# In each turn of the first part, the scores for the maximum move behind the turn's other products

## The chip, the core and the metric

The kernel runs on one core of a Trainium2 chip. The metric is the device time of one execution in microseconds. A core has engines with a queue of instructions each: TensorE (PE, with its weight loads as PEld), VectorE (DVE), ScalarE (ACT), GpSimd (POOL) and SyncE (SP), which issues the DMAs. An engine works off its own queue in order, and the queues wait for one another by semaphores.

## What is computed

The reference is a stack of four gated pairs of attention and feed-forward on x of 4 batches x 512 tokens x 256, with a context of 4 x 1024 x 256. The part that the change touches is the attention of layers 0, 1 and 3 (16 heads of 16; layer 1 with a mask):

```
scores = jnp.einsum('bhqd,bhkd->bhqk', q, k) / scale
attn = jax.nn.softmax(scores, axis=-1)
ctx = jnp.einsum('bhqk,bhkd->bhqd', attn, v)
```

The feed-forwards of layers 0, 1, 2 and the one-head attention of layer 2 lie in the same part of the kernel. The feed-forward of layer 3 (six layers of window attention and a GELU feed-forward) is the last part.

## The kernel before

`build` runs `first_part` and then `last_part`. In the first part the softmax takes two kinds of scores. **M** (L478 on PE) computes the scores of 128 queries against 1024 keys into two PSUM banks, two matmuls of 512 columns, and VectorE reduces them to the maximum of each query (L709; L706 with the mask in layer 1). The 16 maxima of a group of four heads are transposed (**sh**, L488 on PE, L721 on DVE) and sent by a DMA as two more rows of the stacked operands, so that **E** (L496 on PE) computes the scores transposed and less their maximum, again into two banks, and ScalarE takes their exponential (L911). In layer 1 each of E's two matmuls is followed by one that adds the mask (L509). **PV** (L511) multiplies the exponentials with the values, **T** (L912 on ACT, L731 on DVE) takes the sums out and **R** (L737, four pieces on DVE) their reciprocals.

The order is written out by hand. `first_order` (L132) is a list of turns, and a part of a stage is put into a turn. A unit is a layer and a batch; there are 12 units of 64 turns. In unit n, M of number i stands in turn 64n + i and E of number i in turn 64n + i + 20 (`LAG`, L125), so from turn 20 to 767 each turn has one M and one E. PV stands in every second turn, the odd ones. All else is spread over the turns: the projections of the next unit (pj, va), the output projection (wp, wo), norms (ln0 on POOL, ln1 on PE and DVE, ls on ACT and POOL, ln2 and ln3 on PE, DVE and POOL), feed-forwards (f0a, gl, f0p, f0b; qa, qb, qc, q1, m1, m2; r2, k2, r3) and layer 2 (ep, s2p, s2, t2, v2).

Within a turn the parts stand in the order in which they were put. Since E was put 20 steps of the loop earlier than the M of the same turn, E stands first. In turns 20 to 63 of a unit M comes right behind E, and PV and the other products behind M. In turns 0 to 19 of a unit, E, PV, T and R come from the unit before and were put earlier, so the order is E, PV, M, and other products of the unit come behind M. Every engine walks the same list and issues its share of each part.

Three pairs of PSUM banks (0, 2, 4) take M and E in turn: `two = plan(order, (0, 2, 4), ...)` at L392 gives them out in the order of the list, and `left(two, ...)` makes PE wait until the pair has been read. M and E alternate, so M of a turn takes the pair that E of the turn before left (it waits for that exponential), and E of a turn takes the pair that M of two turns before left (it waits for that reduction). The layer 2 attention holds one of the three pairs for 20 turns in units 6 to 9. Banks 6 and 7 (`one`, L389) hold everything else; one of them is nearly always held by PV's sums.

Of the kernel before, what the change touches and what calls it, by code (L numbers as in the profile page):

```python
# [131 lines left out]
def first_order():  # L132


    turn = {}
# [8 lines left out]
    for n, (L, b) in enumerate(UNITS):  # L144
# [4 lines left out]
        for g in range(G4):  # L149
            t = 64 * n + 16 * g  # L150
# [74 lines left out]
    def last_norm(b, at):  # L225
        put(at[0], ("kp", b))
        norm(0, ("n", b), at[1:6])
        put(at[6], ("cp", b))
# [40 lines left out]
        last_norm(b, [t + x for x in (0, 2, 4, 5, 8, 10, 12)])  # L269
    last_norm(2, [end - 20 + x for x in range(7)])  # L270
    last_norm(3, [end + 40] * 7)
    return Order(p for t in sorted(turn) for p in turn[t])


def first_part(nc, a, at, s):
# [3 lines left out]
    X, gates, vec, sm, psum, tokens = at.X, at.gates, at.vec, at.sm, at.psum, at.tokens  # L279
    ident, ident_b, ones_mean = at.ident, at.ident_b, at.ones_mean  # L280
    order = first_order()
    S_ = {name: s(name) for name in (
        "ln0_pool ln1_pe ln1_dve gl_act f0a_dve fr_pool ln1_act ln1_pool ln2_pe ln2_dve ln2_pool ln3_pe ln3_dve pj_pe pj_f pj_act pj_pool pk_act pk_pool va_pe va_dve mc_act M_pe M_dve sha_dve "
# [1694 lines left out]
```

How the kernel before makes its waits and increments, by code:

```python
    def wait_ge(self, sem, value):  # L105
        if self.met.get(sem.name, 0) < value:
            self.engine.wait_ge(sem, value)
            self.met[sem.name] = value
# [12 lines left out]
    def join(self):  # L121
        self.waits.wait_ge(self.sem, self.n)
# [283 lines left out]
        def left(got, key, waits):  # L406
            before = got[key][1]
            if before:
                waits.wait_ge(S_[before[0]], before[1])
# [25 lines left out]
        def tensor_program():  # L436
            for stage, u in order.walk():
                if stage == "ln1":
                    PE.wait_ge(S_["ln0_pool"], at_("ln0", u))
                    left(one, ("ln1", u), PE)
                    tensor.matmul(bank(("ln1", u)), ones_mean[:, :], buf(("ln", u, 0)), start=True, stop=True).then_inc(S_["ln1_pe"], 1)
                elif stage == "ln2":
                    PE.wait_ge(S_["ln1_pool"], at_("ls", u))
                    left(one, ("ln2", u), PE)
                    for tt in range(QT):
                        ins = tensor.matmul(bank(("ln2", u))[:, tt:tt + 1], buf(("ln", u, 0))[:, tt * P:(tt + 1) * P], ones_mean[:, 0:1],
                                            start=True, stop=True)
                    ins.then_inc(S_["ln2_pe"], 1)
                elif stage == "ln3":
                    PE.wait_ge(S_["ln2_pool"], at_("ln2", u))
                    left(one, ("ln3", u), PE)
                    for tt in range(QT):
                        y = ln_stats[:, 1, tt:tt + 1]
```

## Time and profile before

| what | value |
|---|---|
| median of 3 runs | 5087.83 us (5087.26 to 5096.34) |
| the profiled execution's own time | 5102.8 us |
| its span, first to last instruction | 5101.5 us |
| PE busy | 4797.3 us, 94% of the span |
| DVE, ACT, POOL busy | 3351.4, 3207.4, 2482.6 us |
| mean granted TensorE clock | 0.98 |

In the trace, the first E starts at 86.00 us, the last at about 2182 us, and the last part's matmuls (L1404) begin at 2229 us. A row of the timeline gives the start, the duration, the engine, the line and the tiles of an instruction or of several equal ones, and in brackets the idle time of the engine before it with the instruction that ended it. Ends of matmuls are modelled; starts are not, so distances here are taken from start to start. Turns are found by counting: the k-th pair of L485 is the M of turn k, the k-th of L506 the E of turn k + 20.

### The profile page before, as it was taken

The numbers are of one execution on the slowest core, as the hardware profiler recorded it, in microseconds if no ns is written. First come the engines' busy times: TensorE is split into PE (matmuls) and PEld (weight loads), VectorE is DVE, ScalarE is ACT, GpSimd is POOL, SyncE is SP. The second block draws the span as 40 slices with busy tenths as digits, with TensorE's granted clock in tenths as the row PEclk, the third lists the DMA queues.
The fourth block names the chain that finished last, engine by engine and source line by source line (L and its number), as shares of the span: only waits on it lengthen the run. The fifth ranks groups of instructions, "written<-read, shape, count | busy, mean of one in ns | idle before, by whom it ended". The sixth has DMA issues, their size and how long they took to land.

```text
span 5101.5 us, 92455 instructions
## 1 busy us (share of the span) xinstructions
PE 4797.3 (94%) x35412; PEld 3025.0 (59%) x35480; DVE 3351.4 (66%) x6364; ACT 3207.4 (63%) x6722; POOL 2482.6 (49%) x2370
## 2 busy tenths in 40 slices
PE   6999999998989899969999999999999999999998
PEld 2233333343434343248878777777777787777776
DVE  4766666757475667757666766666666666666764
ACT  3566665545445456558777777777767677777762
POOL 3212220212112122158777767677767777776762
PEclk8999999999999999989999999999999999999998
DMA  5232322322232223110000000000000000000000
GB/s 125 54 54 56 65 59 53 64 51 50 57 58 42 46 50 66 27 44 29 14 20 23 22 20 20 18 26 18 20 20 27 18 25 18 20 22 16 26 21 21
DMA packets 125162, 188.98 MB, mean 37 GB/s; under 512 B 18896, under 2 KB 67664, under 8 KB 124496
## 3 DMA queue, kind: packets, MB, share of 16 engines
q1 hardware_dynamic: 124720, 183.06, 16.2%
q8 instruction: 281, 4.60, 0.4%
q14 instruction: 161, 1.32, 0.1%
HBM read 150.09 MB, written 32.51 MB: 36 GB/s over the span
## 4 chain that ended last, share of the span: by engine, by line
PE 67%; DVE 11%; ACT 8%; POOL 7%; issue 5%; DMA 1%; SPq 0%; another core or an unknown queue 0%; DVEq 0%; ACTq 0%; POOLq 0%
PE psum L1357 16%; PE psum L1404 10%; PE psum L520 5%; PE psum L506 5%; PE psum L485 4%; PE psum L1412 3%; PE psum L1445 3%; PE psum L1436 2%; PE psum L467 2%; DVE maxes L709 2%; POOL stats L1736 2%; PE psum L1427 2%; PE psum L475 1%; PE psum L509 1%; ACT probs L911 1%
## 5 line engine op out<-in xcount | busy, mean ns | idle before, releaser
L911 ACT ACTIVATE probs<-psum 128x1024 f32<-128x1024 f32 x768 | 778.7, 1022 | 730.9 <-PE psum L506 433.2
L709 DVE TENSOR_REDUCE maxes<-psum 128x1 f32<-128x1024 f32 x512 | 615.9, 1212 | 324.5 <-PE psum L485 321.4
L1736 POOL TENSOR_TENSOR stats<-stats,minus_half 128x8 f32<-128x8 f32 x384 | 652.4, 1699 | 32.0
L1542 DVE TENSOR_TENSOR lwork<-psum,rotary 128x512 f32<-128x512 f32 x384 | 264.2, 688 | 512.2 <-PE psum L1404 445.6
L1732 POOL TENSOR_TENSOR lwork<-lwork 128x512 f32<-128x512 f32 x384 | 494.7, 1288 | 202.4 <-DVE lwork L1544 202.1
L1676 ACT ACTIVATE lprobs<-psum,small_stats,stats 128x128 f32<-128x128 f32 x1536 | 582.5, 475 | 12.2 <-DVE small_stats L1560 11.3
L1404 PE MATMUL psum<-wqkv_hi,xs_hi 128*128 128x512 f32 (+1 forms) x1536 | 554.4, 361 | 33.1 <-POOL xs_lo L1723 16.5
L506 PE MATMUL psum<-stack 98*128 98x512 bf16 x1536 | 508.8, 387 | 33.7 <-DVE maxes L709 17.5
L485 PE MATMUL psum<-stack 96*128 96x512 bf16 x1536 | 470.2, 389 | 55.9 <-ACT probs L911 45.2
L1404 PE MATMUL psum<-wqkv_hi,xs_lo 128*128 128x512 f32 (+1 forms) x1536 | 519.7, 338 | 0.0
L1404 PE MATMUL psum<-wqkv_lo,xs_hi 128*128 128x512 f32 (+1 forms) x1536 | 519.3, 338 | 0.0
L706 DVE CUSTOM_DVE_ANT_0 psum<-psum,mask_by_query 128x1024 f32<-128x1024 f32 x256 | 314.0, 1230 | 235.0 <-PE psum L485 233.8
L1649 ACT ACTIVATE vals<-psum 128x256 f32<-128x256 f32 x384 | 153.2, 399 | 449.7 <-PE psum L1404 447.6
L520 PE MATMUL psum<-probs,values 128*32 128x512 f32 x3072 | 419.3, 618 | 1.3 <-ACT probs L911 0.6
L506 PEld LDWEIGHTS psum<-stack 98*128 98x128 bf16 x1536 | 140.8, 101 | 366.7 <-issue 214.1
L1404 PEld LDWEIGHTS psum<-wqkv_hi,xs_hi 128*128 128x128 f32 x1536 | 291.2, 190 | 96.2 <-issue 33.3
L485 PEld LDWEIGHTS psum<-stack 96*128 96x128 bf16 x1536 | 135.4, 99 | 331.9 <-ACT probs L911 105.3
L1404 PEld LDWEIGHTS psum<-wqkv_lo,xs_hi 128*128 128x128 f32 x1536 | 291.6, 190 | 42.1 <-issue 5.3
L1657 ACT ACTIVATE lwork<-psum 128x512 f32<-128x512 f32 x384 | 225.6, 588 | 136.8 <-DVE lwork L1544 134.6
L1404 PEld LDWEIGHTS psum<-wqkv_hi,xs_lo 128*128 128x128 f32 x1536 | 290.5, 189 | 33.3
L1059 POOL TENSOR_TENSOR attn<-attn,sums 128x512 f32<-128x512 f32 x48 | 61.0, 1270 | 464.8 <-DVE sums L742 464.8
L1550 DVE TENSOR_REDUCE stats<-lwork 128x8 f32<-128x512 f32 x384 | 263.4, 686 | 27.5 <-ACT lwork L1657 23.4
(240 smaller groups left out, 11626.3 us busy)
## 6 DMA issues: line engine op xcount, KB each, us to landing
stack<-k_parts SPq DMA_DIRECT2D x288, 128.0 KB
staged<-in_quads SPq DMA_DIRECT2D x144, 256.0 KB, 3.1
k_parts<-parts SPq DMA_DIRECT2D x48, 384.0 KB, 2.9
stack<-q_parts SPq DMA_DIRECT2D x288, 64.0 KB
staged<-in_w SPq DMA_DIRECT2D x54, 256.0 KB, 2.7
ctx<-in_ctxT SPq DMA_DIRECT2D x24, 512.0 KB, 4.7
q_parts<-parts SPq DMA_DIRECT2D x24, 384.0 KB, 3.2
arena<-in_ctxT SPq DMA_DIRECT2D x8, 512.0 KB, 4.9
```

Source lines behind the costliest of these rows:

```text
L485: ins = tensor.matmul(ps[:, i, :], q[0:STACK, h, qt * P:(qt + 1) * P], k[0:STACK, h, i * S:(i + 1) * S], start=True, stop=True)
L506: ins = tensor.matmul(ps[:, i, :], ky[0:STACK + 2, h, kt * P:(kt + 1) * P], q[0:STACK + 2, h, :], start=True, stop=L != 1)
L520: ins = tensor.matmul(bank(acc)[32 * h:32 * h + 32, :], values[:, kt, 4 * g + h, :], pr, start=kt == 0, stop=kt == KT - 1)
L706: ins = vector.tensor_tensor_reduce(out=scores, in0=scores, in1=masks_q[:, qt * S2:(qt + 1) * S2], scale=1.0, scalar=-3e38, op0=ALU.add, o ...
L709: ins = vector.tensor_reduce(to, pair(("M", u)), AX.XY, ALU.max)
L911: scalar.activation(probs[:, i % 6, :, :], pair(("E", u)), ACT.Exp).then_inc(S_["E_act"], 1)
L1357: ins = tensor.matmul(ps, l, r, start=first and n == 0, stop=last and n == 2)
L1404: ins = tensor.matmul(to, x_[:, c, b % 2, tok(tt)], w_[:, c * COLS + lo:c * COLS + hi], start=c == 0 and n == 0, stop=c == C - 1 and n == 2)
L1542: vector.tensor_tensor(v4(t1), v4(qk), bc(rotary[:, d % 2, 0, tt], 2, 4), ALU.mult)
L1676: ins = scalar.activation(pr[:, h, :], scores(u)[:, h % 2, h // 2, :], ACT.Exp, bias=st[:, 4 + h:5 + h], scale=y[:, h:h + 1])
L1732: gpsimd.tensor_tensor(t1, t1, t2, ALU.add)
L1736: pool_step(gpsimd.tensor_tensor(st[:, 8:16], st[:, 0:8], minus_half[:, :], ALU.pow))
```

## The change

Each turn's list is sorted, with M last and all else in the order it had.

```diff
@@ -269,7 +269,7 @@
         last_norm(b, [t + x for x in (0, 2, 4, 5, 8, 10, 12)])
     last_norm(2, [end - 20 + x for x in range(7)])
     last_norm(3, [end + 40] * 7)
-    return Order(p for t in sorted(turn) for p in turn[t])
+    return Order(p for t in sorted(turn) for p in sorted(turn[t], key=lambda p: p[0] == "M"))
```

Only PE and DVE have work in M, so the queues of ACT, POOL and SP keep their instructions in the order they had. On PE the two matmuls of M, and on DVE its reduction, move behind the other parts of the same turn.

## Rows read from the trace of the kernel before

**Rows 1.** Windows: engines' busy us (instructions), granted clock, DMA share, GB/s, by stretch
```profile
174.00:203.00 29.00, 24.85 (x136) 6.45 (x133) 22.63 (x25) 16.75 (x17) 2.50 (x2) 1.00 0.31 42
332.00:490.00 158.00, 149.97 (x682) 55.85 (x680) 107.68 (x122) 96.19 (x107) 30.93 (x26) 1.00 0.29 53
```

**Rows 2.** Waits of PE from 86 to 2200 us: total us, times, longest us
```profile
PE psum L485 <- ACT probs L911: 45.2, 72, 2.9
PE psum L506 <- DVE maxes L709: 17.5, 25, 2.0
...
PE psum L446 <- POOL work L1011: 16.1, 13, 1.8
PE psum L568 <- DVE shifts L729: 5.9, 4, 1.7
PE psum L475 <- DVE shifts L729: 5.4, 7, 0.8
```

**Rows 3.** Groups of DVE instructions from 0 to 2300 us: busy us, mean ns
```profile
L709 DVE TENSOR_REDUCE maxes<-psum 128x1 f32<-128x1024 f32 x512 | 615.9, 1212 | 324.5 <-PE psum L485 321.4
...
L742 DVE RECIPROCAL sums<-sums 128x128 f32<-128x128 f32 x192 | 180.4, 942 | 0.1
```

**Rows 4.** Timeline of PE, turns 740 to 750 (unit 11): M right behind E
```profile
2107.30 0.60 PE L506 MATMUL psum<-stack 98*128 98x512 bf16 x2
...
2109.02 0.60 PE L485 MATMUL psum<-stack 96*128 96x512 bf16 x2 [0.25 <-ACT probs L911]
...
2110.56 0.60 PE L506 MATMUL psum<-stack 98*128 98x512 bf16 x2
...
2123.94 0.61 PE L506 MATMUL psum<-stack 98*128 98x512 bf16 x2
```

**Rows 5.** Timeline of PE, turns 70 to 80 (unit 1): E, PV, M
```profile
184.12 0.60 PE L506 MATMUL psum<-stack 98*128 98x512 bf16 x2
...
198.60 0.60 PE L485 MATMUL psum<-stack 96*128 96x512 bf16 x2
...
199.04 0.60 PE L506 MATMUL psum<-stack 98*128 98x512 bf16 x2
...
200.53 0.61 PE L506 MATMUL psum<-stack 98*128 98x512 bf16 x2 [0.45 <-DVE maxes L709]
...
202.50 0.60 PE L506 MATMUL psum<-stack 98*128 98x512 bf16 x2
```

**Rows 6.** Timeline of turns 118 to 120 (unit 1), around the first GELU
```profile
295.57 0.61 PE L506 MATMUL psum<-stack 98*128 98x512 bf16 x2
...
298.94 1.02 ACT L911 ACTIVATE probs<-psum 128x1024 f32<-128x1024 f32 x1
...
300.02 0.61 PE L485 MATMUL psum<-stack 96*128 96x512 bf16 x2 [1.26 <-ACT probs L911]
...
300.50 0.74 DVE L736 STREAM_SHUFFLE sums<-attn 128x512 f32<-128x512 f32 x1
...
301.13 0.74 DVE L750 TENSOR_SCALAR arena<-psum,vecs 128x512 f32<-128x512 f32 x1
...
301.56 0.60 PE L506 MATMUL psum<-stack 98*128 98x512 bf16 x2
```

**Rows 7.** Timeline of turn 82: the first va behind the transposed maxima
```profile
206.51 0.60 PE L485 MATMUL psum<-stack 96*128 96x512 bf16 x2
...
207.94 1.99 PE L475 MATMUL psum<-w_att,ctx 128*128 128x256 f32 x8 [0.83 <-DVE shifts L729]
```

**Rows 8.** Timeline of turns 88 to 93: the end of a norm, and wp behind it
```profile
222.76 0.61 PE L506 MATMUL psum<-stack 98*128 98x512 bf16 x2
...
233.79 1.96 PE L529 MATMUL psum<-attn,w_o 128*128 128x512 f32 x4 [0.80 <-DVE xn L682]
235.58 0.60 PE L506 MATMUL psum<-stack 98*128 98x512 bf16 x2
```

**Rows 9.** Timeline of turn 395, in the quantization of layer 1's feed-forward
```profile
1004.56 0.39 PE L506 MATMUL psum<-stack 98*128 98x512 bf16 x1 [1.10 <-DVE maxes L706]
```

## The prediction

> **What bounds the kernel now.** First the windows view: in unit 2 PE is busy for 149.97 of 158 us at a granted clock of 1.00, the full 2.4 GHz, with DVE at 107.68 and ACT at 96.19 [rows 1]. PE bounds the first part, and the change takes no matmul away. So only PE's waits can change, and the next view is the waits of PE: M waits for the exponential 72 times, 45.2 us of idle, E for the maximum in layers 0 and 3 25 times, 17.5 us; the rest are waits of the other products [rows 2]. The modelled ends hide part of each wait, so I size all waits by distances of starts in the timeline. Only turns 0 to 767, up to some 2160 us, change; the last part stays.
>
> **What moves, in slack.** Call X(t) the other products of turn t, PV included. PE's order was E(t) M(t) X(t) E(t+1) M(t+1); it becomes E(t) X(t) M(t) E(t+1) X(t+1) M(t+1). M(t+1) needs the exponential of E(t): it gains X(t+1) of PE time as slack. E(t+2) needs the maximum of M(t): it loses X(t). So the change buys time for ScalarE with time of VectorE, and VectorE is the busier one [rows 1]. Its reduction takes 1.21 us of each turn [rows 3], and in turns 0 to 19 of a unit one can see what it asks: M starts at 198.60, and the E that needs its bank pair starts at 200.53, 1.93 us later [rows 5]. On DVE the reduction also falls behind the other DVE steps of its turn, and through them behind what those wait for. The queues of ACT, POOL and SP keep their order, DMAs included.
>
> **A. Turns without other products.** A pair of turns with nothing but E, M and one PV needs 2.84 us of PE: E and M 0.44 each (198.60 to 199.04), PV 1.09 (200.53 to 202.50 less 0.88) [rows 5]. With M right behind E it takes 3.26 us (2107.30 to 2110.56), since M at 2109.02 comes 0.40 later than 2107.30 plus three times 0.44 [rows 4]. In the order E, PV, M, E, M, which in such turns is the new order, it takes 3.46 (199.04 to 202.50), since the second E waits for the maximum for 0.61 [rows 5]. So the new order loses 0.20 per pair. With T and R in DVE's queue, eight turns take 13.38 us in the old order (2110.56 to 2123.94) and 14.92 in the new (184.12 to 199.04): 1.54 more [rows 4, 5]. From the order in the code I count, in layers 0 and 3 and turns 20 to 63, 6 such groups of eight (one in units 0, 8, 9, 10, two in unit 11) and 23 more pairs: 6 x 1.54 + 23 x 0.20 = 13.8. Layer 1's E has the mask matmuls and so more cover; its 19 pairs cost between 0 and 0.20 each, and I take 1.7. A: +15.5, bounds +8 and +20.
>
> **B. The bank behind sh.** The one bank that is left for other products stays taken until DVE has copied the transposed maxima, and DVE does that behind the reduction of the same turn. So va starts 1.43 us behind the M of its turn instead of 0.44: 1.0 lost, of which 0.83 shows as idle [rows 7]. This happens 7 times, and 4 times with m1, 5.9 us of idle in all [rows 2]. In the new order sh and its DVE steps go ahead of M, and the bank is free when va comes; E(t+1) is covered by va itself, 1.7 us. B: 7 x 1.0 + 4 of m1's 5.9 = -11, bounds -6 and -13.
>
> **C. The GELU.** In units 1 to 4 ScalarE loads tables for a GELU three times in turns 20 to 63 (a fourth falls in turn 1 of the next unit, where little changes). The next exponential ends late and M waits 1.26 us of idle [rows 6], 1.43 by starts. With PV and f0a ahead of M some 0.3 of this remains: -1.1 each time. But the first GELU meets a T in turn 54, and there the new order puts the reduction behind T's shuffle and f0a's copy. From rows 6: E starts at 295.57; the exponential, late, starts at 298.94, T's copy follows, the shuffle starts at 300.50 and f0a's copy at 301.13, which takes 0.74. The reduction, in the old order done before all that, now starts at about 301.85, and the E of turn 120 starts at 303.1 instead of 301.56: +1.6. A unit: 1.6 - 2 x 1.1 = -0.6; three of them -1.8, and in unit 4, where the mask matmuls hide more of the old wait, +0.5. C: -1.3, bounds -10 (no new wait at T) and +5.
>
> **D. The end of a norm in turns 88 to 93.** Four reciprocals of 0.94 us [rows 3] stand in DVE's queue, ln3's two steps behind them, and wp waits for its bank for 0.80 [rows 8]. The old order takes 12.82 (222.76 to 235.58). In the new one M of turn 89 comes behind PV and ln2, its reduction and all behind it start later; the E of turn 91 gets the 0.61 of A, and ln3 is done some 0.3 later relative to wp, while the 0.40 in front of turn 91's M goes. Adding up both queues I get 13.57, +0.75; in layer 1 about +0.5. In turn 86 ln1 no longer stands behind a reduction, -0.3. Six units: 4 x 0.75 + 2 x 0.5 - 5 x 0.3 = +2.5, bounds -3 and +6.
>
> **E. The quantization in units 6 to 9.** qb, qc and q1 keep DVE late, and E already waits behind it [rows 9]. Each reduction gets one such step more ahead of it, while other waits there shrink. No row shows it; bounds are no cost and twice the 1.10 of rows 9, 2.2 per unit. I take the middle, 1.0: +4 (0 to +9).
>
> **F. The rest of units 6 to 9.** Where a product waits for a chain that ends in POOL or ACT behind the exponential (ln2, 13 times, 16.1 us [rows 2]), M used to run inside the wait and now runs after it: up to 0.44 each, +5.7. Where the chain goes through DVE it starts earlier, by up to one reduction less the 0.44: about -5. M's waits for late exponentials in turns with other products go: about -3. F: -2, bounds -10 and +8.
>
> **Sum.** 15.5 - 11 - 1.3 + 2.5 + 4 - 2 = +7.7, rounded to +7: 5102.8, the profiled execution's own time, would become 5110. That execution lies 15 us above the median of the runs shown; a difference of this kind should carry over, so the forecast is 5087.8 + 7 = **5095 us**.
>
> **Rivals.**
> Faster: VectorE keeps up, E waits no longer than now, and M's waits for the exponential go. For it: 45.2 us of them [rows 2], and the gain of C and B. Against it: the 1.93 us of rows 5, which an even turn without other products can't cover. Price: with half of the waits gone and B, 0.5 x 45.2 + 11 = 34 less, 5054 at best; with A at half its cost 5068. It decides where the maximum is back within the 1.31 us of M, E and M.
> Slower, clearly: reductions queue behind other DVE steps that wait for ScalarE, as in C's turn 54, in more places (qb, the norms, T). Price: A +15.5, D +6, E +9, F +8, C +5, and B only -6: +37, 5125 at the far end; I take 5107. It decides from a DVE queue that is later than M, E and M together.
> Nothing: the same matmuls in an order that turns 0 to 19 largely have already, waits only change places: 5088. It lies inside my forecast's band.
> The clock: in turns 64 to 80, with E waiting 0.61 in each pair, the granted clock is 1.00 [rows 1, 5]. If more short waits let it fall to 1.2 GHz in A's 47 pairs, each would need 2.84 us more: +133, 5220. The page "TensorE: Matmul & The Clock Gate" of the Trainium skill says in its section on psum-queue depth-cycling that a PE that pauses often and briefly between groups while it cycles through PSUM banks may see its clock go up and down; that would make the change much slower. Rows 1 speak against it.
>
> **Chances.** What a measurement here can tell from no change is about 0.2%, 10 us. My forecast's case, within 5078 to 5098, has 0.45, since A and B, the two terms that rest on rows, nearly cancel. Clearly slower has 0.35 and the clock 0.03; clearly faster 0.17. The range leaves out about one in ten at each end: 5075, the middle of the faster case, to 5115, beyond which E, F and the clock would have to go wrong together. Faster 0.17, same 0.45, slower 0.38.
>
> **What the profile of the changed kernel would show.** A: pairs in turns 740 to 766 at 3.46 us, with E waiting for L709 where M waited for L911. B: no wait of L475 or L568 for L729. C: no idle before M at 310 us or so, but a wait of E for L709 near 302 us of 1.5 us or more. D: 13.6 us from the E of turn 88 to that of turn 93. In the waits, M on the exponential well below 45 us, E on the maximum well above 17.5. I am wrong if E's wait grows by less than M's shrinks in A's turns, or if the clock in units 0, 10 and 11 falls.

## The result and the profile after

The changed kernel takes 5109.3 us (median of 6) where the kernel before took 5092.4 beside it. The ratio is 1.0038, 95% interval 1.0028 to 1.0049: between 17 us slower by the medians and 19 by the ratio. The forecast of 5095 was too low by 14, of which 4.5 is the kernel before, 5092.4 here where the forecast stood on 5087.8; the range held it.

The two profiled executions differ by 6.4 us only (5101.5 and 5107.9), because the one shown of before took longer than any timed execution of it (5084 to 5100). A second profile of before (the first experiment below, span 5085.1) differs from the first in its spells at 1.2 GHz and hardly elsewhere, so I compare with that one from here on. From the E of turn 20 to that of turn 787 it takes 2085.6 us and the changed kernel 2106.4: 20.8 longer. The last part does not change. The loss is +5.6 in units 0 to 5, +9.0 in units 6 to 9, +6.2 in units 10 and 11. Little of it is the clock: the first part has 76.5 us at 1.2 GHz where the second profile of before has 69.0, and the granted clock of the six executions, 0.9825 in the mean, is that of the kernel before, whose means beside the experiments below are 0.9823 to 0.9828.

Waits of PE from 86 to 2200 us in the changed kernel (columns as in [rows 2]):

```profile
PE psum L506 <- DVE maxes L709: 56.4, 82, 2.9
PE psum L506 <- DVE maxes L706: 20.6, 23, 2.5
...
PE psum L446 <- POOL work L1011: 17.1, 16, 2.3
...
PE psum L485 <- ACT probs L911: 6.9, 10, 2.5
...
PE psum L568 <- DVE shifts L729: 3.0, 4, 0.8
```

Against [rows 2], M's wait for the exponential went from 45.2 to 6.9 us, va's wait behind sh (L475 for L729, 5.4) no longer appears, m1's went from 5.9 to 3.0, and E's wait for the maximum grew from 17.5 to 56.4, and in layer 1 (L706) from 7.5 to 20.6. ScalarE's waits were exchanged for VectorE's, as the prediction said.

**Turns 740 to 750**, PE's E instructions (start, duration, wait), to compare with [rows 4]:

```profile
2114.56 0.60 PE L506 MATMUL psum<-stack 98*128 98x512 bf16 x2
...
2116.04 0.60 PE L506 MATMUL psum<-stack 98*128 98x512 bf16 x2 [0.45 <-DVE maxes L709]
...
2118.01 0.60 PE L506 MATMUL psum<-stack 98*128 98x512 bf16 x2
...
2132.93 0.60 PE L506 MATMUL psum<-stack 98*128 98x512 bf16 x2
```

The pair is 3.45 us (2114.56 to 2118.01) where it was 3.26, and the eight turns behind it, with T and R, take 14.92 (to 2132.93) where they took 13.38. Both are the predicted sizes. Where M waited 0.25 for L911, E now waits 0.45 for L709.

**Turn 82**, for [rows 7]: va comes 0.49 us behind E, and the next E, covered by va, at 212.04 without a wait; the turn went from 3.70 to 2.75.

```profile
209.29 0.59 PE L506 MATMUL psum<-stack 98*128 98x512 bf16 x2
...
209.78 1.99 PE L475 MATMUL psum<-w_att,ctx 128*128 128x256 f32 x8
211.61 0.60 PE L485 MATMUL psum<-stack 96*128 96x512 bf16 x2
...
212.04 0.59 PE L506 MATMUL psum<-stack 98*128 98x512 bf16 x2
```

**Turns 118 to 120**, for [rows 6], timeline of PE and DVE:

```profile
300.34 0.59 PE L506 MATMUL psum<-stack 98*128 98x512 bf16 x2
...
302.68 0.75 DVE L736 STREAM_SHUFFLE sums<-attn 128x512 f32<-128x512 f32 x1
...
302.69 1.07 PE L520 MATMUL psum<-probs,values 128*32 128x512 f32 x8 [1.75 <-ACT attn L918]
...
303.31 0.74 DVE L750 TENSOR_SCALAR arena<-psum,vecs 128x512 f32<-128x512 f32 x1
...
303.96 2.36 DVE L709 TENSOR_REDUCE maxes<-psum 128x1 f32<-128x1024 f32 x2
305.24 1.03 PE L506 MATMUL psum<-stack 98*128 98x512 bf16 x2 [0.94 <-DVE maxes L709]
```

The queue on DVE is the predicted one: shuffle, f0a's copy, then two reductions, and turn 119 takes 4.90 us instead of 3.40. Two things were not predicted. PV, now ahead of M, waits 1.75 for T's copy on ScalarE (L918), because the bank that the planner gives it is the one that T frees. (It is the same bank as before; there M, which waited for the late exponential, stood between.) And behind these two pauses of PE its clock falls to 1.2 GHz here, as the windows view shows (us; PE, PEld, DVE, ACT, POOL busy; granted clock; DMA share; GB/s), and the E at 305.24 takes 1.03 instead of 0.60:

```profile
290.00:304.30 14.30, 12.54 (x57) 4.02 (x55) 7.83 (x10) 9.21 (x10) 0.00 (x0) 1.00 0.66 84
304.30:311.10 6.80, 5.86 (x10) 2.08 (x10) 4.15 (x5) 1.02 (x1) 0.00 (x0) 0.50 0.01 2
311.10:325.00 13.90, 13.63 (x61) 4.83 (x60) 11.22 (x12) 11.75 (x11) 1.27 (x1) 1.00 0.00 0
```

The pauses alone do not settle that. Turns 183 and 184 of unit 2 have the same two, the turn takes 4.90 as well, and the granted clock stays at 1.00 (timeline of PE, then the windows view):

```profile
461.80 1.06 PE L520 MATMUL psum<-probs,values 128*32 128x512 f32 x8 [1.75 <-ACT attn L918]
...
464.35 0.61 PE L506 MATMUL psum<-stack 98*128 98x512 bf16 x2 [0.95 <-DVE maxes L709]
```

```profile
459.00:468.00 9.00, 6.30 (x33) 1.99 (x31) 5.78 (x8) 5.10 (x6) 0.00 (x0) 1.00 0.17 19
```

### The profile page after: what moved, and what is told of

It reads as the page before. It is cut to its first block, busy times and chain, and to the rows that moved or that the text cites. A ratio compares the mean times of both kernels' runs of the same rounds, so it can differ in the third digit from the quotient of the medians.

```text
span 5107.9 us, 92455 instructions
## 1 busy us (share of the span) xinstructions
PE 4786.8 (94%) x35412; PEld 3019.9 (59%) x35480; DVE 3349.5 (66%) x6364; ACT 3214.1 (63%) x6722; POOL 2479.5 (49%) x2370
## 4 chain that ended last, share of the span: by engine, by line
PE 68%; DVE 11%; ACT 8%; POOL 7%; issue 4%; DMA 1%; SPq 0%; another core or an unknown queue 0%; DVEq 0%; ACTq 0%; POOLq 0%
PE psum L1357 16%; PE psum L1404 10%; PE psum L520 6%; PE psum L506 5%; PE psum L485 4%; PE psum L1412 3%; PE psum L1445 3%; DVE maxes L709 3%; PE psum L1436 2%; PE psum L467 2%; PE psum L1427 2%; POOL stats L1736 2%; PE psum L475 2%; PE psum L509 1%; POOL lwork L1732 1%
## 5 line engine op out<-in xcount | busy, mean ns | idle before, releaser
L911 ACT ACTIVATE probs<-psum 128x1024 f32<-128x1024 f32 x768 | 783.1, 1023 | 803.0 <-PE psum L506 470.4
L709 DVE TENSOR_REDUCE maxes<-psum 128x1 f32<-128x1024 f32 x512 | 615.9, 1213 | 265.4 <-PE psum L485 265.0
L1676 ACT ACTIVATE lprobs<-psum,small_stats,stats 128x128 f32<-128x128 f32 x1536 | 582.5, 475 | 13.1 <-DVE small_stats L1560 12.2
L506 PE MATMUL psum<-stack 98*128 98x512 bf16 x1536 | 506.2, 385 | 86.6 <-DVE maxes L709 56.4
L485 PE MATMUL psum<-stack 96*128 96x512 bf16 x1536 | 467.8, 387 | 18.6 <-DMA stack<-in_ones 7.7
L706 DVE CUSTOM_DVE_ANT_0 psum<-psum,mask_by_query 128x1024 f32<-128x1024 f32 x256 | 313.9, 1228 | 184.9 <-PE psum L485 184.7
L485 PEld LDWEIGHTS psum<-stack 96*128 96x128 bf16 x1536 | 135.1, 101 | 383.8 <-issue 282.4
```

The costliest lines, as they stand in the source:

```text
L485: ins = tensor.matmul(ps[:, i, :], q[0:STACK, h, qt * P:(qt + 1) * P], k[0:STACK, h, i * S:(i + 1) * S], start=True, stop=True)
L506: ins = tensor.matmul(ps[:, i, :], ky[0:STACK + 2, h, kt * P:(kt + 1) * P], q[0:STACK + 2, h, :], start=True, stop=L != 1)
L706: ins = vector.tensor_tensor_reduce(out=scores, in0=scores, in1=masks_q[:, qt * S2:(qt + 1) * S2], scale=1.0, scalar=-3e38, op0=ALU.add, o ...
L709: ins = vector.tensor_reduce(to, pair(("M", u)), AX.XY, ALU.max)
L911: scalar.activation(probs[:, i % 6, :, :], pair(("E", u)), ACT.Exp).then_inc(S_["E_act"], 1)
L1676: ins = scalar.activation(pr[:, h, :], scores(u)[:, h % 2, h // 2, :], ACT.Exp, bias=st[:, 4 + h:5 + h], scale=y[:, h:h + 1])
```

## Experiments

My theory before them: the change gives PE cover against ScalarE and takes it against VectorE; it wins behind sh and behind a GELU, and loses where nothing but M, E and M covers VectorE's 1.93 us, and where a reduction queues behind a step that is late. Rivals: the loss sits in one engine's queue alone; it is in the middle units; it is the clock. Each median stands beside the median of before measured with it on the same chip.

**The kernel before, again.** No edit.

> The kernel before once more, unchanged, for a second profile: the executions of it lie in two groups, near 5087.5 and near 5096, and the profiled one took 5102.8, longer than either. If the half-clock stretches of the first part set the group, a profile of an execution near 5088 has fewer of them or has them where PE does not bound, and each product turn outside them is as in the first profile. If something else sets it (the start of the run or the last part), the first part is the same to 3 us and the rest differs.

5086.4 us. The first part is 2085.6 us, against 2095.6 in the first profile, and up to unit 6 the two agree within 0.05 us a unit. From unit 6 on it is 10 shorter, and the granted clock shows why: 69.0 us of the first part at 1.2 GHz instead of 92.7. In unit 11, which has the same instructions in both, the windows view of the first profile says

```profile
2028.95:2162.00 133.05, 121.90 (x596) 39.48 (x593) 102.60 (x119) 69.73 (x74) 13.45 (x11) 0.94 0.22 32
```

and that of the second

```profile
2020.17:2149.14 128.97, 117.56 (x596) 38.12 (x593) 102.32 (x119) 69.68 (x74) 13.43 (x11) 0.97 0.23 33
```

So 10 us of this kernel's time is where the clock happens to fall, which no edit set. The timed executions of before agree: those near 5099 us had a mean granted clock of 0.981, those near 5087 one of 0.983.

**M last in the turns with sh only.**

```
    names = {t: {p[0] for p in turn[t]} for t in turn}
    def last(t):
        return "sh" in names[t]
    return Order(p for t in sorted(turn) for p in (sorted(turn[t], key=lambda p: p[0] == "M") if last(t) else turn[t]))
```

> One part alone: the scores for the maximum (M) go last only in the turns that hold the transposition of the maxima (sh), 46 of the 768 turns; all other turns are as before. My theory (the gain is the bank behind sh, the loss is spread over the turns without other products): only the gain is left. Between the traces of before and after the turn behind sh with va fell by 0.95 us six times and by 0.68 once, the one with m1 by 0.94 twice and by 0.17 twice, 8.6 in all: 5092 - 9 = 5083, and turn 18 of units 1 to 4 at 2.75 us instead of 3.69. Rival (any reduction that moves behind other steps of VectorE costs as much as the products gain): 5092 or above, with the gain in turn 18 given back in turns 19 and 20.

5086.6 beside 5089.8; ratio 0.9987 (0.9979 to 0.9996): between 3 us faster by the medians and 7 by the ratio, of the 9 expected. Units 1 to 3 are 1.6 us shorter each: turn 18 takes 2.59 instead of 3.70, and the f0a behind sh in turn 50 gains 0.53 less 0.21. Nothing is given back in turns 19 and 20. Turn by turn the theory holds and the rival falls.

**M last behind the GELUs too.**

```
        return "sh" in names[t] or t % 64 > 20 and "gl" in names.get(t - 2, ())
```

> M goes last in the turns with sh and in turns 55, 59 and 63 of units 1 to 4, two turns behind a GELU; everywhere else it stays first, turn 54 with its T included. My theory (a product ahead of M covers the late exponential, and only the T in turn 54 and the turns without products cost): the 9 us of the sh turns, and 1.09 us in each of turns 55, 59 and 63 of units 1 to 3 and about 0.55 in unit 4, together 11.5: 5092 - 20 = 5072. Rival (the late exponential comes out of another wait, since ScalarE stays as late as it was and E then waits for the bank pair): 5083, as with the sh turns alone, and turns 56, 60 or 0 longer by what 55, 59 and 63 lose.

5080.4 beside 5089.8; ratio 0.9982 (0.9973 to 0.9991), 9 us faster and half of what was expected. Turns 59 and 63 of units 1 to 3 fell by 1.09 each, as said. Turn 55 rose by 0.39: PV, now ahead of M, meets T's copy there even with M first in turn 54. Neither account had that. The rows are of turn 183 (timeline; L526 is PV, L742 the shuffle, L491 is M):

```profile
449.74 0.60 PE L512 MATMUL psum<-stack 98*128 98x512 bf16 x2
...
452.08 0.75 DVE L742 STREAM_SHUFFLE sums<-attn 128x512 f32<-128x512 f32 x1
452.09 1.07 PE L526 MATMUL psum<-probs,values 128*32 128x512 f32 x8 [1.75 <-ACT attn L924]
...
453.53 0.60 PE L512 MATMUL psum<-stack 98*128 98x512 bf16 x2
```

The E at 453.53 waits for nothing, so PV's bank by itself makes the turn 3.79.

**The changed kernel with M first again in turns without other products.** `other` holds the names of all products but E, M and PV.

```
    def last(t):
        return any(other & names.get(x, set()) for x in (t - 1, t, t + 1))
```

> The changed kernel with one part undone: M goes first again in the turns without any product but E, M and PV whose two neighbours have none either (in layers 0 and 3 turns 46 to 63 of unit 0 and most of 46 to 63 and of 22 to 40 in units 10 and 11, in layer 1 turns 46 to 63 of unit 5). My theory (the loss is 0.20 us in each such pair of turns and 1.54 in each eight with T and R): the changed kernel less about 12, so 5109 - 12 = 5097. Rival (these turns are a wash, and the loss is the clock that falls after the longer waits, or the turns of the second layer): within 4 us of the changed kernel, 5105 or above.

5101.5 beside 5089.8; ratio 1.0019 (1.0011 to 1.0028): 7.8 below the changed kernel's median. That one was measured another time; with each kernel set against the before beside it, it is 5 by the medians and 10 by the ratios. Expected were 12. The exempt turns run exactly as before (0.88 and 2.38 in each pair). By units the change back is worth 3.7 in unit 0, 2.0 in unit 5, 2.6 in unit 10 and 1.9 in unit 11. The time at 1.2 GHz in these units is the same in both (18.2 and 18.4 us). A is real, and is about half of the loss (10.2 of 20.8 in the profiles).

**VectorE's order alone**, with TensorE's as before:

```
     order = first_order()
+    m_last = first_order(True)
...
         def vector_program():
...
-            for stage, u in order.walk():
+            order.now = len(order.parts)
+            for stage, u in m_last.walk():
```

> Half of the change: only VectorE takes its steps in the new order (the reduction of the maximum behind the other steps of its turn), while TensorE makes M right behind E, as before. My theory (a pair without other products loses 0.20 because PE gives M late, while the eight turns with T and R lose 1.54 because VectorE takes the shuffle and reciprocals ahead of the reduction): pairs stay at 3.26 us, the eights take about 14.4; the 7 us of va behind sh come as in the changed kernel; turn 55 in units 1 to 4 takes 1.5 longer; turns 59 and 63 keep the wait for the exponential. Sum -8 + 6 + 6 + 3 = +7, 5099. Rival (all of the loss comes from TensorE's order): 5084 or below, since the gain behind sh is left alone. Rival (all of it comes from VectorE's queue): 5105 or above.

5185.5 beside 5089.8; ratio 1.0187 (1.0173 to 1.0201), 95 us slower, beyond all three accounts. In units 10 and 11 it answers the question: the pair of turns 740 and 741 takes 3.26, as before, while the eight turns behind it take 14.92 (2196.79 to 2211.71). So VectorE's order alone makes the whole 1.54 of the eight. The 0.20 of a pair is left to PE's order, since in such a pair VectorE has nothing but the reductions. Most of the rest lies in units 6 to 9, 77 us. Turn 416 shows how (timeline of PE and DVE; this kernel's L487 is L485, its L796 the maximum of the one-head attention, whose scores s2 makes):

```profile
1097.91 1.23 DVE L796 TENSOR_REDUCE stat<-psum 128x1 f32<-128x1024 f32 x1 [7.16 <-PE psum L591]
...
1100.39 0.61 PE L487 MATMUL psum<-stack 96*128 96x512 bf16 x2 [1.64 <-DVE maxes L709]
```

DVE stood 7.16 us for s2's product, with the reduction of a finished M behind that step in its queue; then the next M waited 1.64 for the reduction. My sum had no term for this, since with both orders changed s2 comes ahead of M on PE as well.

**TensorE's order alone** (the same second order in the tensor program, except in turns with m1, ln1 or ln3).

> The other half of the change: only TensorE makes M last (except in turns with m1, ln1 or ln3, where it keeps the order of before), while VectorE takes its steps in the order of before, the reduction first. The mirror kernel, with VectorE's order alone, took 96 us more than before, 72 of them in units 6 to 9, and kept the pairs at 3.26 us while the eight turns with T and R took 14.9. Theory (each engine's queue must follow the order in which the other makes its inputs): VectorE's steps for the other products now stand behind a reduction whose scores PE makes after those products, so units 6 to 9 lose again, 10 or more each, and units 1 to 4 some too: 5089 + 50 or more, 5140 or above; pairs 3.46, the eight turns near 14.2. Rival (only VectorE's order hurts; PE's costs A alone): 5089 + 12 = 5101.

5276.8 beside 5091.1; ratio 1.0359 (1.0341 to 1.0378), 186 us slower, as the theory said and more. In units 6 to 9 it is 116 us. Now the steps of DVE that other products need stand behind reductions whose M is made late (the one at 403.21 waited 0.80 for it; this kernel's L488 is M). In turn 156, the place in unit 2 that turn 92 of [rows 8] has in unit 1, wp's bank is freed by ln3's second step (L685), and

```profile
403.21 1.22 DVE L712 TENSOR_REDUCE maxes<-psum 128x1 f32<-128x1024 f32 x1 [0.80 <-PE psum L488]
...
407.21 1.16 DVE L712 TENSOR_REDUCE maxes<-psum 128x1 f32<-128x1024 f32 x1
...
408.29 1.27 DVE L685 TENSOR_TENSOR xn<-xn,psum 128x512 f32<-128x512 f32 x2
409.70 3.09 PE L532 MATMUL psum<-attn,w_o 128*128 128x512 f32 x4 [2.16 <-DVE xn L685]
```

wp waits 2.16 where [rows 8] had 0.80, and its matmuls then run partly at 1.2 GHz (granted clock 0.66 from 409 to 414; 3.09 us instead of 1.96). The eight turns take 14.24 and three of their pairs 3.46, as said; but the pair of turns 740 and 741 takes 2.84, less than before, and why is not known. The rival falls: each half of the change is worse than the whole.

**T behind M in turn 54 of units 1 to 4**, in the changed kernel:

```
key=lambda p: 2 * (p[0] == "T" and t % 64 == 54 and 0 < t // 64 < 5) + (p[0] == "M")
```

> The changed kernel, with T (the copy of the accumulators and VectorE's shuffle) behind M in turn 54 of units 1 to 4 alone. My theory (in turn 54 the reduction waits behind the shuffle, which waits for ScalarE's copy, which stands behind the late exponential): the wait of 1.5 us in turn 55 goes, at least to the 3.40 us of before, 1.5 a unit, and with it the half clock that follows it in units 2 and 4 (2.9, 0.5 and 2.5 us): 6 to 12 less than the changed kernel, 5109 - 8 = 5101. Rival (the reduction is late because M itself now stands behind f0a on PE): turn 55 stays at 4.9 and the time at 5109.

5101.9 beside 5088.8; ratio 1.0024 (1.0015 to 1.0033): 7.4 less than the changed kernel's median (each against the before beside it: 4 by the medians, 7 by the ratios), near the 8 expected. Turn 119 takes 2.30:

```profile
300.98 1.06 PE L520 MATMUL psum<-probs,values 128*32 128x512 f32 x8
...
302.71 0.60 PE L506 MATMUL psum<-stack 98*128 98x512 bf16 x2
302.74 0.74 DVE L736 STREAM_SHUFFLE sums<-attn 128x512 f32<-128x512 f32 x1
```

The E comes 2.5 us earlier and nothing waits: the reduction of turn 118 goes ahead of the shuffle, and the planner now gives PV the bank of f0a, which is free at 300.98. The stretch from 304.30 to 311.10 has its full clock again. Both causes go with this edit; the bank alone makes the turn 3.79 (above), and the queue on DVE the other 1.1 of the 4.90, since turn 183 takes 4.90 at full clock. Turns 54 to 63 of units 1 to 4 take 13.4 us less than in the changed kernel, 11.6 less than before.

**Half of the reduction**, in the kernel before and in the changed one:

```
-                        ins = vector.tensor_reduce(to, pair(("M", u)), AX.XY, ALU.max)
+                        ins = vector.tensor_reduce(to, pair(("M", u))[:, 0, :], AX.X, ALU.max)
```

> The kernel before with half of a cost taken away: in layers 0 and 3 the reduction reads one of the two PSUM banks of the scores, so the shift is the maximum over half of the keys and the output differs. The reduction should take some 0.65 us instead of 1.21. Theory: M waits for the exponential as before, pairs without other products stay at 3.26 us, E's 25 waits for the maximum (17.5 us) and the waits behind sh shrink by half or more: 5092 - 15 = 5077.

> The changed kernel with the same half of the reduction left out in layers 0 and 3 (the shift is the maximum over half of the keys). My theory (the change trades time for ScalarE against time for VectorE, and VectorE's 1.93 us from M to the E that needs the bank is what loses): with the shorter reduction that time is some 1.35 us, about the 1.31 of M, E and M, and the pairs without other products take 2.9 instead of 3.26: the changed order is now the faster one, by about 47 x 0.35 = 16: 15 below half_before. Rival (the loss is in the order of the products on PE or in POOL's and ACT's chains): the changed order stays 10 or more above half_before.

5043.5 and 5064.4 (before 5088.8). The first is a miss of its own: 45 less than before where I expected 15, and only part of that is the clock (47.6 us at 1.2 GHz in the first part for 69.0); the rest was not taken apart. The changed order stays 21 us above, which by my expectation goes to the rival. The reduction does take 684 ns instead of 1212, and turn by turn the theory is right: in the changed order the pair of turns 740 and 741 takes 2.93

```profile
2083.68 0.60 PE L506 MATMUL psum<-stack 98*128 98x512 bf16 x2
2083.88 0.69 DVE L709 TENSOR_REDUCE maxes<-psum 128x1 f32<-128x512 f32 x1 [1.50 <-PE psum L485]
...
2086.61 0.60 PE L506 MATMUL psum<-stack 98*128 98x512 bf16 x2
```

against 3.25 in the old order, and units 0, 10 and 11 together are 7.9 shorter in the new order, where with the whole reduction they are 10.3 longer. What turns the sum is units 6 and 7, 10.1 longer (layer 1, whose reduction was not halved), and above all units 8 and 9, 24.1 longer. Windows view of these units in the old order, then the waits of M and E in them:

```profile
1422.00:1848.00 426.00, 386.96 (x1817) 165.99 (x1816) 207.31 (x344) 222.61 (x280) 84.00 (x71) 0.98 0.26 50
```

```profile
PE psum L485 <- ACT probs L911: 8.7, 14, 2.6
...
PE psum L506 <- DVE maxes L709: 1.5, 2, 0.8
```

The same two views in the new order, where M has no wait left in the list:

```profile
1431.00:1882.00 451.00, 407.67 (x1821) 174.04 (x1819) 205.66 (x346) 223.59 (x280) 84.00 (x71) 0.93 0.25 48
```

```profile
PE psum L506 <- DVE maxes L709: 10.0, 11, 2.4
```

M's and E's waits are 10.2 and 10.0 us together, all waits of the list 37.8 and 42.2, but PE is busy 20.7 us longer with the same instructions, at a granted clock of 0.93 instead of 0.98: 64.8 us at 1.2 GHz instead of 20.5. The mean clock of the five executions each says the same: 0.985 to 0.986 in the old order, 0.980 to 0.983 in the new. So with a fast VectorE the order wins in A's turns, and a cost of another kind, the clock, takes more than that back in the middle units. The order alone does not bring that about: with the whole reduction these two units have 34.1 and 44.4 us at 1.2 GHz in the old order (two profiles of before), and 27.3 and 44.4 in the new (the changed kernel and the next experiment).

**The new order in units 6 to 9 alone.**

```
key=lambda p: 384 <= t < 640 and p[0] == "M"
```

> M goes last in the turns of units 6 to 9 (384 to 639) alone; all other turns are as before. Between the second profile of before and that of the changed kernel these four units went from 904.1 to 913.1 us, 9.0 longer, where I had forecast about 1 (m1's bank -4.5, A's share 3, E 4, F -2). If the order of these turns costs this much: 5089 + 9 = 5098. Rival (the 9 us are the chance places of the half-clock stretches, and turn by turn the middle units are a wash): 5089, within 4.

5105.2 beside 5091.1; ratio 1.0019 (1.0011 to 1.0028), between 10 us by the ratio and 14 by the medians. The middle units alone carry half of the loss or more; the rival falls, and the mean clock of these executions, 0.983, is no lower than before's. In this profile they take 922.2 us (913.1 in the changed kernel, 904.1 before), the longest of the three also by the clock (68.3 us at 1.2 GHz for 44.4 and 54.6).

**A version with the gains alone**, and the same with k2, r2 and r3:

```
    def place(t, p):
        names = {q[0] for q in turn[t]}
        units_1_to_4 = 64 <= t < 320
        if p[0] == "T" and units_1_to_4 and t % 64 == 54:
            return 2
        return int(p[0] == "M" and (units_1_to_4 or "sh" in names))
    return Order(p for t in sorted(turn) for p in sorted(turn[t], key=lambda p: place(t, p)))
...
        # second version
        return int(p[0] == "M" and (units_1_to_4 or "sh" in names or t >= 384 and bool({"k2", "r2", "r3"} & names)))
```

> M last where the profiles show a gain alone: in all turns of units 1 to 4 (there with T behind M in turn 54), and in the turns with sh of the other units. In the profiles units 1 to 4 took 637.9 us before, 638.0 in the changed kernel, 634.9 with M last in the turns with sh and behind the GELU, and 623.1 in the changed kernel with T put back: 14.8 less than before; the sh turns of units 0, 5, 10 and 11 give some 3 more. Theory (the terms add): 5089 - 18 = 5071, below all kernels so far. Rival (the half clock that goes here comes back elsewhere, or units 6 to 9 shift): 5080, as the kernel with sh and GELU turns.

> The same, and M last also in the turns of units 6 to 10 with k2, r2 or r3, whose products wait for chains that end in VectorE. Turn by turn these fell in the changed kernel (turn 62 by 1.5 to 2.5, turn 2 by 1.1 to 1.8, turn 4 by 0.6 to 1.3, turn 6 by 0.5), but turns 54 to 61 before them had grown by 2.5 to 3.4, which is left out here. Theory (the gains are their own): 8 to 12 less than the kernel without these turns, about 5062. Rival (a chain that ends later only gives its lateness back; the product waits as long wherever M stands): equal to the kernel without them within 3.

The first takes 5075.5 beside 5091.1, ratio 0.9969 (0.9958 to 0.9981): 16 us faster than before, against 18 expected, and faster than both kernels of this case. From 171 to 804 us, about units 1 to 4, M waits 4.4 us for the exponential instead of 15.4, and E 5.9 for the maximum instead of 4.5. The second takes 5085.0 beside 5091.1 (0.9987), 9 more, so both its accounts fall: its r2, put ahead of M, waits 13.1 us for the mix on DVE (L813 in before) instead of 5.0, and M stands behind it. That the gains of those turns were lateness given back, and are losses without the lateness, fits this but is argued: in the two profiles, the first taken of its longest execution (5085.7), units 6 to 9 differ by 2 us only.

## Why the prediction was off by 14 us

Measured terms are from the second profile of before to the changed one. Between the two profiles of before, 23.7 us more at 1.2 GHz went with 10.0 us more time, so I estimate 0.4 us for each us at 1.2 GHz. Two slips of the arithmetic are small: the sum of +7.7 was rounded to +7, and the price of the faster rival with A at half its cost is 5054 and 8, 5062 and not 5068.

- **A, right in each event, wrong in where it applies.** Pair and eight cost 0.20 and 1.54, within 0.01. Outside units 6 to 9 A cost 10.2 in the profiles and 5 to 10 in time, of some 12. In units 6 to 9 I counted one eight each in units 8 and 9, 3.1 us, and nearly nothing in layer 1. Turns 54 to 61 of these units cost 8.3. A norm runs there, and M now stands behind its ln1 (turn 55) or ln3 (turn 59) on PE, and M's reduction behind the norm's own step of 1.28 us on DVE. Only E and M are left to cover it, so the E after the next waits: in units 6 and 7 each turn 56 and 60 takes 2.31 instead of 1.31. In unit 9 turn 56 takes 2.24 instead of 0.87 (PE and DVE; L674 is ln1's step):

```profile
1868.86 0.60 PE L485 MATMUL psum<-stack 96*128 96x512 bf16 x2
1869.06 1.28 DVE L674 TENSOR_TENSOR xn<-x_resid,psum 128x512 f32<-128x512 f32 x2 [0.22 <-PE psum L441]
1869.30 0.60 PE L506 MATMUL psum<-stack 98*128 98x512 bf16 x2
...
1870.27 1.22 DVE L709 TENSOR_REDUCE maxes<-psum 128x1 f32<-128x1024 f32 x1
...
1871.54 0.60 PE L506 MATMUL psum<-stack 98*128 98x512 bf16 x2 [1.21 <-DVE maxes L709]
```

- **B.** va behind sh gave -6.4 of -7. m1 gave -2.2 of -4: in layer 1 the turn fell by 0.17, in layer 3 by 0.94. [rows 2] gave m1 5.9 us of idle, and I took it as if it ended with the bank.
- **C, the sign.** Turn by turn the term is -1.6, close to -1.3: +1.50 in turn 55, -1.09 in turns 59 and 63. That the +1.50 is near the +1.6 is in part luck: the queue on DVE makes 1.1 of it and PV's bank, which I had left out, 0.39. The clock behind turn 55 was left out as well; it cost 2.9 in unit 1 and 0.5 in unit 3, and nothing in unit 2. Turns 54 to 63 came out at +1.8 instead of -1.3, and unit 4 lost 2.5 more: 0.9 in turn 3, which is as long at full clock with T behind M, and 1.6 in turn 4 at 1.2 GHz.
- **D** came out at -0.3, not +2.5: in turns 90 to 92 it is +0.62, -0.41 and +0.17, and turn 86 gives 0.27 back.
- **E** came out at +3.6 in turns 9 to 15 (forecast +4), with 6.9 us less at 1.2 GHz than before, an estimated 3 us; so the waits cost more, and the agreement is in part luck. **F**, the other turns of units 6 to 9, came out at -0.7 (forecast -2), as a difference of large parts: 18 to 53 lost 13, with M behind a waiting product at 0.43 in turns 22 and 36, as sized, and some 4 by the clock (10.3 us more at 1.2 GHz); 62 to 7, with k2, r2 and r3, gave 14 back, by the same estimate half of it by the clock (17.1 us less).

These make 14.3 of the 20.8. The remaining 6.5 lie mainly in unit 11 (3.6, of which its 10.2 us at 1.2 GHz instead of 6.8 can make 1.7 at most) and in unit 4 (the 2.5 above); what makes the rest is open.

So the step that failed most is A in the norm turns of the middle units, costed by pairs of another kind: 8.3 for 3.1. Behind it come C, where PV's bank and a fall of the clock were put at nothing (+1.8 for -1.3), and m1 in B (-2.2 for -4); D, 2.8 below its forecast, hid part of this. The clock is not what made the loss as a whole, since its mean is the same in both kernels. It moved: 13.6 us at 1.2 GHz in units 1 to 4 where before has none, and 44.4 in units 6 to 9 where before has 54.6, so that by my estimate the waits there cost some 4 us more than the 9.0. A's pairs in unit 10 ran at 2.4 GHz throughout, as the forecast had it; the spells came at single places.

The rival "slower, clearly" named rightly that reductions queue behind other DVE steps (turn 55, and turns 56 and 60 of the middle units, where the step waits for PE and not for ScalarE). That its 5107 is so near is luck: its prices for D, E and F, +6, +9 and +8, came out at -0.3, +3.6 and -0.7.

The Trainium skill's page "TensorE: Matmul & The Clock Gate" says in its section on psum-queue depth-cycling that in a kernel which cycles through PSUM banks, frequent micro-idles between groups made the clock go back and forth. The traces bear it out in part: 13.6 us at 1.2 GHz in units 1 to 4 of the changed kernel, where before has none, but none that begins in the evenly paused pairs.

## What to carry to other kernels

Reordering one engine's work moves cover from one partner to another: list, for each turn, which partner answers last and what PE has to do meanwhile, and do the reorder only in the turns where the partner that gains is the late one (here 16 us faster, against 19 slower for all turns). Engines that hand each other work should change their order together; half a change cost 95 and 186 us here. When two profiles of one kernel differ, subtract the spells of low clock before reading a few microseconds out of them.

## What the runs showed of the hardware beside that

The clock can cost more than the waits that it follows. Two profiles of the same kernel differ by 23.7 us at 1.2 GHz and 10 us of first part; a pause of 1.75 us and one of 0.94 or 0.95 us behind it were followed by 6.8 us at 1.2 GHz in unit 1 of the changed kernel and by none in unit 2; and in units 8 and 9 of the two half-reduction kernels waits of M and E of almost the same sum (10.2 and 10.0 us) stood beside 20.5 and 64.8 us at 1.2 GHz. Which sequence of waits lets it fall was not found out.
